# Wide attention rebuilt: paired maxima, halves in turn, and the low parts cut between two groups of maxima

**Trace summary.** The page is one execution under the profiler, slowest core; times in us unless marked ns, Lnnn a source line. Parts: engine busy times, 40 slices in busy tenths (PEclk is TensorE's granted clock), DMA queues, the critical chain, the costliest instruction groups (busy, mean ns, idle before and its releaser), DMA issues. The chain is left out here.

```text
span 4104.7 us, 48284 instructions
## 1 busy us (share of the span) xinstructions
PE 3556.5 (87%) x18573; PEld 1247.0 (30%) x18573; DVE 2905.4 (71%) x4100; ACT 2078.2 (51%) x2717; POOL 1482.0 (36%) x1030
## 2 busy tenths in 40 slices
PE   3999996579999777888887699999999999999987
PEld 2333333323333241111114323333233323333325
DVE  4777775477777547999994477777776676777763
ACT  1455553235555437999993234444444444444433
POOL 0233330101111100000000057777777777777760
PEclk7899997779999875555557689999999999999998
DMA  3111100210010102112110000000000000000000
GB/s 108 55 43 42 38 28 24 69 40 28 21 36 28 33 31 23 12 18 18 16 8 0 1 1 1 1 1 1 1 1 1 1 1 1 1 1 1 1 1 11
DMA packets 65684, 76.10 MB, mean 19 GB/s; under 512 B 48045, under 2 KB 50093, under 8 KB 64430
## 3 DMA queue, kind: packets, MB, share of 16 engines
q1 hardware_dynamic: 54638, 59.33, 6.2%
q0 software_dynamic: 10816, 13.68, 1.3%
HBM read 53.94 MB, written 19.01 MB: 18 GB/s over the span
## 5 line engine op out<-in xcount | busy, mean ns | idle before, releaser
L1360 POOL TENSOR_TENSOR wi_acc<-wi_acc,wi_pr 128x1024 f32<-128x1024 f32 x448 | 1101.4, 2477 | 190.7 <-ACT wi_pr L1561 190.5
L1561 ACT ACTIVATE wi_pr<-ps,wi_undo 128x1024 f32<-128x1024 f32 x512 | 568.3, 1113 | 766.9 <-PE ps L1386 746.3
L601 DVE TENSOR_REDUCE na_pmax<-ps 128x1 f32<-128x512 f32 (+2 forms) x1360 | 761.5, 607 | 251.3 <-PE ps L514 164.3
L1619 DVE TENSOR_REDUCE wi_pmax<-ps 128x1 f32<-128x512 f32 x1088 | 717.9, 688 | 249.4 <-PE ps L1420 243.0
L591 ACT ACTIVATE na_pr<-ps 128x1024 f32<-128x1024 f32 (+7 forms) x768 | 591.2, 775 | 596.4 <-PE ps L480 480.4
L962 PE MATMUL ps<-di_qs,di_ks 72*128 72x512 bf16 x1024 | 528.9, 621 | 84.9 <-ACT ps L990 28.3
L973 DVE TENSOR_REDUCE di_m_head<-ps 128x1 f32<-128x1024 f32 x512 | 580.6, 1212 | 14.4 <-PE ps L962 14.4
L1395 PE MATMUL ps<-wi_pr,wi_v 128*64 128x512 f32 x2048 | 567.8, 633 | 24.0 <-DVE wi_ou L1656 24.0
L990 ACT ACTIVATE ps<-ps,di_m_head 128x1024 f32<-128x1024 f32 x512 | 557.1, 1091 | 21.6 <-DVE di_m_head L973 21.6
L511 PE MATMUL ps<-na_ks,na_qs 96*128 96x512 bf16 (+3 forms) x1366 | 451.3, 365 | 105.0 <-DMA na_ks<-k_parts 103.8
L463 POOL DMA_DIRECT2D num_den<-na_us x256 | 138.8, 576 | 934.2 <-ACT na_us L582 932.1
(11 more groups left out here) (260 smaller groups left out, 3315.0 us busy)
## 6 DMA issues: line engine op xcount, KB each, us to landing
na_qs<-q_parts SPq DMA_DIRECT2D x54, 96.0 KB
na_ks<-k_parts SPq DMA_DIRECT2D x54, 96.0 KB
q_parts<-na_qp SPq DMA_DIRECT2D x9, 512.0 KB
k_parts<-na_kp SPq DMA_DIRECT2D x9, 512.0 KB
bf_tu<-f_up POOLq DMA_DIRECT2D x9, 512.0 KB, 5.3
bf_td<-f_down POOLq DMA_DIRECT2D x9, 512.0 KB, 6.0
di_qs<-dq_parts SPq DMA_DIRECT2D x144, 32.0 KB
di_ks<-dk_parts SPq DMA_DIRECT2D x144, 32.0 KB
```

Of the source, the lines that this page charges most:

```text
L601: nc.vector.tensor_reduce(pmax[:, j:j + 1], ps[:, MAXB[j % len(MAXB)], 0:m], AX.X, ALU.max).then_inc(max_out.sem, 1)
L1360: nc.gpsimd.tensor_tensor(part, so_far, pr[:, n % RING, :], ALU.add).then_inc(summed.sem, 1 + (n == 3) * NH)
L1561: nc.scalar.activation(pr[:, n % RING, :], ps[:, slot(n):slot(n) + 2, :].rearrange("p a b -> p (a b)"), ACT.Exp, scale=undo[:, b:b + 1]).t ...
L1619: nc.vector.tensor_reduce(pmax[:, j:j + 1], take(e0 + j, first), AX.X, ALU.max).then_inc(took_v.sem, 1)
```

**Timings so far.**

| | before |
|---|---|
| time, median of 3 | 4102.65 us (4099.19 to 4105.93) |
| profiled execution | 4106.62 us, its span 4104.7 us |
| TensorE busy | 3556.5 us (87%) |
| VectorE busy | 2905.4 us (71%) |
| ScalarE busy | 2078.2 us (51%) |
| GpSimd busy | 1482.0 us (36%) |
| first and last copy of a head's output (L1656) | at 2494.1 and 3979.5 us, 15 heads apart |

**Computes.**

```python
Q = jnp.einsum('btd,hkd->bthk', x, W_Q) + b_Q
K = jnp.einsum('btd,hkd->bthk', x, W_K) + b_K
V = jnp.einsum('btd,hkd->bthk', x, W_V) + b_V
scores = jnp.einsum('bqhk,bshk->bhqs', Q, K) / jnp.sqrt(jnp.asarray(d_head, x.dtype))
attn = jax.nn.softmax(scores, axis=-1)
out_h = jnp.einsum('bhqs,bshk->bqhk', attn, V)
return jnp.einsum('bqhk,hdk->bqd', out_h, W_O) + b_O
```

**Patch.**

- The maxima come in pairs: two matmuls of 64 rows each, one on the upper and one on the lower half of the array's rows, from high parts of queries and keys alone; VectorE reduces both banks of the ring with one instruction of 1024 elements. For the second half of the rows the queries, and for the first half the keys, are copied by DMA.
- Pairs stand at fixed places, three in two pieces, from the eleventh piece on. Half of the maxima of the first head move behind its first pieces.
- VectorE's order in a head: 16 pairs, their cut, the low parts of queries and keys (`cut_q`, `cut_k`), 16 pairs, their cut.
- Pieces go through all keys for one half of the queries, then for the other. Scores of two pieces are followed by the value products of two.
- ScalarE copies the turned maxima, the sums and the head's output from PSUM (VectorE did). The staging copies on GpSimd are gone: weights are read in place.
- Output products take two heads at once (128 rows), every other head. The bias of the values goes into the output bias once, ahead of the heads.
- No maxima are made beside the last head.

```diff
-                def maxima(j, buf, e, order, before):
-
-                    i, c = divmod(j, CH)
-                    out = entry(e, order, before)
-                    nc.tensor.matmul(out, qq[:, buf, i * P:(i + 1) * P], kk[:, buf, chunk(c)], start=True,
-                                     stop=True).then_inc(given.sem, 1)
+                def maxima(h, j):
+
+                    i, cc = divmod(j, 2)
+                    low, high = entry("max", h, 2 * j), entry("max", h, 2 * j + 1)
+                    tile = slice(i * P, (i + 1) * P)
+                    nc.tensor.matmul(low, qq[0:HD, h % 2, tile], kh[0:HD, h % 2, chunk(2 * cc)], start=True,
+                                     stop=True, tile_position=(0, 0)).then_inc(given.sem, 1)
+                    nc.tensor.matmul(high, qq[HD:P, h % 2, tile], kk[HD:P, h % 2, chunk(2 * cc + 1)], start=True,
+                                     stop=True, tile_position=(HD, 0)).then_inc(given.sem, 1)
...
+SUM_AT, QK_AT, V_AT, OUT_AT = (0, 1), ((0, 2), (1, 1)), (1, 2), ((3, 1), (3, 2))
+TURN_LOW, TURN_HIGH, TURN_HIGH_FIRST = (12, 1), (2, 1), (6, 1)
+MAX_AT = [(d, x) for d in range(5, TURNS) for x in range(3)][:MAX_ENTRIES // 2]
+MAX_FIRST_AT = [(d, x) for d in range(0, TURNS) for x in range(3)][:MAX_ENTRIES // 4]
...
+                for h in range(H):
+                    for d in range(TURNS):
+                        between(h, (d, 0))
+                        for x in (1, 2):
+                            n = 2 * d + 1 + x
+                            if h * NP + n < H * NP:
+                                score(h + n // NP, n % NP)
+                            between(h, (d, x))
+                        if h == 0 and d == TURNS // 2:
+                            pe.wait_ge(biased.sem, biased.base + 2)
+                        apply(h, 2 * d)
+                        apply(h, 2 * d + 1)
...
+                def take_maxima(h, pairs):
+                    for j in pairs:
+                        e = number["max", h, 2 * j]
+                        dve.wait_ge(given.sem, given.base + e + 2)
+                        nc.vector.tensor_reduce(pmax[:, 2 * j:2 * j + 2], ps[:, RINGB:RINGB + 2, :], AX.X,
+                                                ALU.max).then_inc(took_v.sem, 2)
...
+                    if h < H - 1:
+                        take_maxima(h + 1, range(MAX_ENTRIES // 4))
+                        cut_maxima(h + 1, 0)
+                        cut_q(h + 1)
+                        cut_k(h + 1)
+                        take_maxima(h + 1, range(MAX_ENTRIES // 4, MAX_ENTRIES // 2))
+                        cut_maxima(h + 1, 1)
```

More of the change, by code:

```diff
@@ L1243, in wide_scales, with wide_ring, maxima_due @@
         sig.passed(n)
+def wide_ring():
+    order = [("a", "qk", 0, c) for c in range(CH)] + [("a", "v", 0, v) for v in range(V_ENTRIES)]
+    order += [("v", "max", 0, e) for e in range(MAX_ENTRIES // 2)] + [("a", "turn", 0, c) for c in range(CH // 2)]
+    for h in range(H + 1):
+        for at in [(d, x) for d in range(TURNS) for x in range(3)]:
+            if h >= 1 and at == SUM_AT:
+                order += [("a", "sum", h - 1, half) for half in range(2)]
+            if h < H - 1 and at in QK_AT:
+                order += [("a", "qk", h + 1, 2 * QK_AT.index(at) + c) for c in range(2)]
+            if h < H - 1 and at == V_AT:
+                order += [("a", "v", h + 1, v) for v in range(V_ENTRIES)]
+            if h >= 2 and h % 2 == 0 and at in OUT_AT:
+                order += [("v", "out", h // 2 - 1, 2 * OUT_AT.index(at) + c) for c in range(2)]
+            for head, j in maxima_due(h, at):
+                order += [("v", "max", head, 2 * j + n) for n in range(2)]
+            if h < H - 1 and at == TURN_LOW:
+                order += [("a", "turn", h + 1, c) for c in range(CH // 2)]
+            if h < H and at == (TURN_HIGH_FIRST if h == 0 else TURN_HIGH):
+                order += [("a", "turn", h, CH // 2 + c) for c in range(CH // 2)]
+    return order
+V_ENTRIES = 2
+MAX_ENTRIES = TT * CH
+TURNS = TT
+SUM_AT, QK_AT, V_AT, OUT_AT = (0, 1), ((0, 2), (1, 1)), (1, 2), ((3, 1), (3, 2))
+TURN_LOW, TURN_HIGH, TURN_HIGH_FIRST = (12, 1), (2, 1), (6, 1)
+MAX_AT = [(d, x) for d in range(5, TURNS) for x in range(3)][:MAX_ENTRIES // 2]
+MAX_FIRST_AT = [(d, x) for d in range(0, TURNS) for x in range(3)][:MAX_ENTRIES // 4]
+def maxima_due(h, at):
+    due = [(0, MAX_ENTRIES // 4 + n) for n, where in enumerate(MAX_FIRST_AT) if h == 0 and where == at]
+    return due + [(h + 1, n) for n, where in enumerate(MAX_AT) if h < H - 1 and where == at]
 def wide_attention(k, w):
@@ L1253, in wide_attention, with taken_by @@
     wide_scales(k, w)
[L1254 to L1258, removed]
-    KR = HD + MAX_PARTS
[L1262 to L1272, removed]
-    RINGB, OUTB = 4, 6
-    assert BODY % 2 == 0 and START % 2 == 0 and START_ORDER.count("a") == BODY_A and NP % RING == 0
-    VB = TT // n_v
-    bv0 = COLS.index("d_bv0")
+    NP = 2 * TT
+    RING = 4
+    KR = HD + MAX_PARTS
+    RINGB, OUTB = 4, 6
+    VB = TT // V_ENTRIES
+    order = wide_ring()
+    number = {tuple(entry[1:]): e for e, entry in enumerate(order)}
+    def taken_by(who, e):
+        return sum(entry[0] == who for entry in order[:e + 1])
     given, took_a, took_v = k.sig("wi_given"), k.sig("wi_took_a"), k.sig("wi_took_v")
+    took = {"a": took_a, "v": took_v}
     scored, exped, applied, summed = (k.sig(n) for n in ("wi_scored", "wi_exped", "wi_applied", "wi_summed"))
-    cast, cut, copied_k, staged, late = (k.sig(n) for n in ("wi_cast", "wi_cut", "wi_copied_k", "wi_staged", "wi_late"))
+    cast, cut, dup_q, dup_k = (k.sig(n) for n in ("wi_cast", "wi_cut", "wi_dup_q", "wi_dup_k"))
     cleared, maxed, ctx_out, normed, biased = (
@@ L1326, in _ @@
[L1326 to L1361, removed]
@@ new lines, in _ @@
+                nc.gpsimd.memset(kh[HD:KR, :, :], UNIT).then_inc(cleared.sem, 1)
+                for h in range(H):
+                    for n in range(NP):
+                        half, t = divmod(n, TT)
+                        if t == 0:
+                            continue
+                        index = h * NP + n
+                        pool.wait_ge(exped.sem, exped.base + index + 1)
+                        part = acc[:, h % 2, half, :]
+                        if t == 1:
+                            if h >= 2:
+                                pool.wait_ge(given.sem, given.base + number["sum", h - 2, half] + 1)
+                            so_far = pr[:, (n - 1) % RING, :]
+                        else:
+                            pool.wait_ge(summed.sem, summed.base + index)
+                            so_far = part
+                        nc.gpsimd.tensor_tensor(part, so_far, pr[:, n % RING, :], ALU.add
+                                                ).then_inc(summed.sem, 2 if t == 1 else 1)
@@ L1363, in _, with entry @@
             @block.tensor
             def _(pe):
[L1365 to L1381, removed]
+                def entry(*name):
+                    e = number[name]
+                    if e >= 2:
+                        who = order[e - 2][0]
+                        pe.wait_ge(took[who].sem, took[who].base + taken_by(who, e - 2))
+                    return bank(e)
@@ new lines, in score @@
+                def score(h, n):
+                    half, t = divmod(n, TT)
+                    index, buf = h * NP + n, h % 2
+                    if index >= 2:
+                        pe.wait_ge(exped.sem, exped.base + index - 1)
+                    if n == 0:
+                        pe.wait_ge(cut.sem, cut.base + 2 * (h + 1))
+                        pe.wait_ge(took_a.sem, took_a.base + taken_by("a", number["turn", h, 1]))
+                    if n == TT:
+                        pe.wait_ge(took_a.sem, took_a.base + taken_by("a", number["turn", h, 3]))
+                    cols = [chunk(2 * half + c) for c in range(2)]
@@ L1388, in score, with apply, project_qk, project_v @@
                     mm.then_inc(scored.sem, 1)
[L1390 to L1397, removed]
+                def apply(h, n):
+                    half, t = divmod(n, TT)
+                    pe.wait_ge(exped.sem, exped.base + h * NP + n + 1)
+                    if n == 0:
+                        pe.wait_ge(took_a.sem, took_a.base + taken_by("a", number["v", h, V_ENTRIES - 1]))
+                    if t == 0 and h >= 1:
+                        pe.wait_ge(ctx_out.sem, ctx_out.base + 2 * (h - 1) + half + 1)
+                    for g in range(2):
+                        sub = (g + h) % 2
+                        mm = nc.tensor.matmul(ps[g * HD:(g + 1) * HD, OUTB + half, :], vf[:, h % 2, t, :],
+                                              pr[:, n % RING, sub * BANK:(sub + 1) * BANK], start=(t == 0),
+                                              stop=(t == TT - 1), tile_position=(0, g * HD))
                     mm.then_inc(applied.sem, 1)
-                def project_qk(e0, chunks, order, before):
```

(192 more changed lines are left out.)

245 lines of the change are left out of this document (62 added, 183 removed).

**Estimate beforehand.** It took TensorE as the attention's limit, with pairs waiting full rounds and for low parts. Middle heads +75, first +12, last -17, start -26, tail and overlaps -14 were summed to +30, giving 4130 us, range 4055 to 4190.

**After the run.** The kernel now needs 2.1% more time.

| | before | after |
|---|---|---|
| time, median | 4103.41 us | 4188.76 us |
| ratio | | 1.0211 (95% interval 1.0196 to 1.0225) |
| span of the profiled execution | 4104.7 us | 4188.4 us |
| TensorE busy | 3556.5 us | 3427.8 us |
| VectorE busy | 2905.4 us | 2696.9 us |

The change costs 85 us. TensorE and VectorE both have less to do and the kernel is slower, so the time is in waits and in TensorE's clock. One execution, the profiled one of the first experiment, took 5298.8 us at a granted clock of 0.54; it is left out of that run's median.

A forecast was written before the change was run, and what follows sets the result against it.

The forecast's parts named there:

- the two mechanisms: Attention heads: a pair fills both banks, so the next waits a full round; the low parts stop TensorE at pair 18.
- 14 middle heads: Attention heads between first and last: 104 to 105 us each in place of 99, +75 us in all.
- first head: First attention head: it carries extra maxima, +12 us.
- last head, tail, "overlaps": End of attention: last head without maxima about 82 us, bound by GpSimd's adds (-17); tail and overlaps about -14.
- start: Ahead of the first head: half of the maxima, in pairs, and no staging copies on GpSimd, -26 us.
- A round takes about 1.75 us, two pieces 5.7 us, 61 us a head: Pairs of maxima: matmul to reduction 0.43 us, reduction 1.21, way back; 32 pairs cost 61 us, 5 more than before.
- The low parts and the cut of the first maxima stand between pair 16 and pair 17, TensorE stops at pair 18, about 7 us: VectorE between the groups of maxima: low parts 2.28 + 3.61 us, cut about 1.5; about 7 us more a head.
- Gained back about 6 us: Each head: 16 waits for turned maxima and for copied context, and a little output product, saved; about 6 us.
- The strongest way to the other side: Whole kernel: pair waits overlap with GpSimd's and ScalarE's, removed matmuls count fully; 98 us a head, 4050 us; faster 0.29.

The follow-up runs named there:

- the first experiment: The changed kernel with the low parts of queries and keys computed ahead of the first 16 pairs of maxima: 4088.46 us, ratio to before 0.9972.

**Why the prediction was wrong.**

It forecast slower by about 27 us, at 4130 us, and 85 us were measured, at 4188.8. The direction and the two mechanisms that it named were right. The step that failed is the price of a middle head: the round between two pairs was taken at 1.75 us and took 1.89 (40 us of the kernel), and TensorE's half clock behind the long wait was put at nothing and cost 2.2 us a head (31 us). Its terms against what the traces show, in us:

| term | forecast | measured |
|---|---|---|
| 14 middle heads | +75 | +112 |
| first head | +12 | +22 |
| last head, tail, "overlaps" | -31 | -24 |
| start | -26 | -21 |
| outside the attention | 0 | -5 |
| sum | +30 | +84 |

**The main cause, outright.** VectorE computes the low parts of the next queries and keys between the two groups of maxima, while TensorE, whose instructions run in program order, already stands at the next pair; scores and value products wait behind it. A wait of 7.15 us in each head, and about 5 us at half clock behind it, cost 8.8 us of a head by the trace. With the low parts moved out of that place alone (the queries' ahead of the output product, the keys' ahead of the first pair) the kernel took 4063.7 us, 125 us less, and a middle head 98.4 us in place of 107.0. That is more than the whole loss of 85 us.

**Why the rest of the rebuild doesn't show as a gain in the heads.** Without that wait a head still takes 98.4 us where it took 99.0, though TensorE has half as many steps of maxima. The pair holds both banks of the ring, and the next waits until both are reduced: two pieces with three pairs took 5.97 us, so maxima and the pieces around them took 63.7 us in place of 56. With each bank reduced, freed and waited for by itself, and nothing else changed, the kernel took 4051.2 us, 138 us less than the changed one, though TensorE still waited 6.7 us in each head for the low parts. So this second cost is about as large as the main one. They were shown one at a time; both removed properly at once wasn't run, so whether the gains add stays open.

**Step by step.**

- "A round takes about 1.75 us, two pieces 5.7 us, 61 us a head": the mechanism was right; the round is 1.89 us and two pieces take 5.97, which is 2.9 us of a head and 40 us of the kernel. Most of the difference lies between the pair's matmuls and the start of the reduction: 0.53 us (3084.81 to 3085.34), where 0.43 had been read off single maxima. The reduction takes 1.23 us where 1.21 were taken, and the way back 0.14 us (3086.57 to 3086.71) where 0.11 were allowed.
- "The low parts and the cut of the first maxima stand between pair 16 and pair 17, TensorE stops at pair 18, about 7 us": 6.6 us beyond an ordinary round, and at that pair. Two of its parts were off and made up for each other, which is luck: the keys' low part took 4.32 us where 3.61 were taken, and the cut 0.75 us (3086.57 to 3087.32) where 1.5 were put, a figure that its rows don't hold. And the forecast priced the wait alone. The slow clock behind it was not in the sum: 2.2 us a head, 31 us of the kernel. The trace of the kernel before had a stretch at the lower clock too (a mean granted clock of 0.97 in a head), and it went unused.
- "Gained back about 6 us" from waits and the output product: with the two terms above taken from the measured head, 107.0 - 63.7 - 8.8 = 34.5 us are left for the rest, where the forecast had 43 - 6 = 37. This term was about 2.5 us too careful, although the rest holds the second slow stretch, 1.5 us in most heads, which nobody forecast.
- "104 to 105 us in place of 99, over 14 heads +75": the terms come to 99 + 5 + 7 - 6 = 105 us, which is +84 over 14 heads. The slip took 9 us off the sum.
- "The first head carries extra maxima, +12": it was +22, and the forecast gave no working. 8.0 us of it are what every head got. A first head was 5.9 us longer than a middle one before, too (104.9 and 99.0), and is 20.2 us longer now. If those 5.9 us stayed, its 16 extra pairs cost 14 us, 0.9 us each.
- "The last head 82 us, -17; tail and overlaps about -14": together -24. The last head gave far more, 68.4 us in place of 99.0, and the tail cost 6 us where a gain was forecast, as TensorE waits 7.63 us there for the last of GpSimd's adds. That these adds bound the end of the network was right; the -14 had no row behind it, and that the two together miss by only 7 us is luck.
- "The start -26": -21.1, right in kind. Its 16 pairs alone take 2.09 us each, at the lower clock, against 1.39 us for two single maxima before.
- "The strongest way to the other side: waits overlap, TensorE's removed work counts in full, 98 us a head": the waits weren't hidden. 98.4 us a head needed the low parts moved, and 98.9 each bank freed by itself.

**What to carry to other kernels.**

Halving the matmuls of a side product gained nothing here once its buffers no longer alternated: price the full round (matmul, reduction, way back) against the work that stands between two issues, and free and await each bank on its own. Both are needed: with one reduction for each bank, but both waits still ahead of the first matmul, only 23 us came back in place of 138. On an engine that runs in order, a long step of the consumer has to lie where the producer isn't about to issue; look for a place where the consumer is idle (VectorE stood idle 7 us ahead of the output product here). A long wait on TensorE cost its length and then a stretch at the lower clock (7.15 us and 2.2 us here), so add the second term.

**What the hardware showed beyond expectation.**

- In the changed kernel VectorE's low part of the keys took 4.32 us beside GpSimd's adds, and the same instruction 2.29 us in the start, where GpSimd does nothing. GpSimd's adds in that stretch took longer as well: two in 8.74 us, where a single one nearby takes 2.35 us:

```profile
3083.92 2.35 POOL L1356 TENSOR_TENSOR wi_acc<-wi_acc,wi_pr 128x1024 f32<-128x1024 f32 x1
3087.41 8.74 POOL L1356 TENSOR_TENSOR wi_acc<-wi_acc,wi_pr 128x1024 f32<-128x1024 f32 x2 [1.14 <-ACT wi_pr L1573]
```

  The Trainium skill's page "SBUF — State Buffer", section "Who interferes with whom", says that a VectorE instruction with two inputs in SBUF contends with a GpSimd instruction that reads SBUF, and that the pair of ports they share is an exclusive lock. The trace agrees in kind: both low parts have two SBUF inputs. So a part of the 7.15 us may be this contention, by estimate up to 2.0 us (4.32 - 2.29); no run here took GpSimd's adds away, so the share isn't shown. The kernel before has it too, but less: the keys' low part took 3.61 us in the mean there.
- With the low parts ahead of the first 16 pairs and one reduction for each bank, a wait of 2.48 us was followed by slow value products too (2.96 us in place of 1.94). Waits of about 0.5 us in every round didn't bring this: with the low parts moved as above and the short waits all left, the granted clock of the middle heads was 0.99 in the mean.
